# Scores of a top-32 attention contracted over 128 rows with keys masked for eight heads, instead of over 32 rows with keys masked for two

**Profiler page.** The page is one execution under the profiler, slowest core; times in us unless marked ns, Lnnn a source line. Parts: engine busy times, 40 slices in busy tenths (PEclk is TensorE's granted clock), DMA queues, the critical chain, the costliest instruction groups (busy, mean ns, idle before and its releaser), DMA issues. The chain is left out here.

```text
span 2384.1 us, 37855 instructions
## 1 busy us (share of the span) xinstructions
PE 1941.4 (81%) x9332; PEld 1165.6 (49%) x9333; DVE 1390.0 (58%) x4508; ACT 812.4 (34%) x1709; POOL 667.6 (28%) x895
## 2 busy tenths in 40 slices
PE   5979997599998166989898888988887655999990
PEld 4855555367666123444444444444433343676760
DVE  3544443544443412888878879697989924444445
ACT  1224442011111021655555555555555521111110
POOL 2321110122322102242425252424343410333321
PEclk9999997699999556565656665566665557999995
DMA  8300002000000430000000000000002031111103
GB/s 276 99 10 10 9 9 107 31 33 32 32 33 29 151 100 0 5 1 6 1 5 0 5 0 5 0 1 4 0 6 107 1 115 58 33 33 33 33 29 108
DMA packets 57858, 92.52 MB, mean 39 GB/s; under 512 B 5968, under 2 KB 47760, under 8 KB 57232
## 3 DMA queue, kind: packets, MB, share of 16 engines
q1 hardware_dynamic: 36592, 57.50, 6.9%
q0 software_dynamic: 7488, 20.46, 2.7%
q10 hardware_dynamic: 13664, 13.38, 1.9%
HBM read 74.81 MB, written 16.52 MB: 38 GB/s over the span
## 5 line engine op out<-in xcount | busy, mean ns | idle before, releaser
L1230 POOL TENSOR_TENSOR c_prob<-c_kept,c_prob 128x512 f32<-128x512 f32 x128 | 162.5, 1269 | 588.3 <-ACT c_prob L1716 588.3
L1844 DVE MATCH_REPLACE8 w_up<-c_top,w_up 128x256 f32<-128x256 f32 x768 | 308.3, 409 | 0.7 <-issue 0.4
L2265 PE MATMUL e_u<-w_up,e_xgT 128*128 x624 | 286.1, 602 | 1.9 <-DVE e_xgT L2325 1.4
L1840 DVE MAX8 c_top<-w_up 128x8 f32<-128x256 f32 x768 | 285.7, 413 | 0.8 <-DVE c_top L1840 0.2
L2286 PE MATMUL e_yb<-w_down,e_hidT 128*128 x1248 | 282.5, 380 | 1.1 <-DVE e_hidT L2333 1.1
L2315 ACT ACTIVATE e_hid<-e_raw 128x512 f32<-128x512 f32 x156 | 98.3, 630 | 529.8 <-DVE e_raw L2345 529.8
L2286 PEld LDWEIGHTS e_yb<-w_down,e_hidT 128*128 128x128 f32 x1248 | 231.6, 190 | 30.3 <-issue 2.5
L1416 PE MATMUL c_s<-c_kz,c_qT 32*128 32x512 f32 x256 | 222.2, 962 | 13.7 <-ACT c_kz L1639 12.2
L1426 PE MATMUL c_t<-ident,c_prob 128*128 128x128 f32 x512 | 131.9, 407 | 92.8 <-POOL c_prob L1230 92.6
L1426 PEld LDWEIGHTS c_t<-ident,c_prob 128*128 128x128 f32 x512 | 84.3, 202 | 229.3 <-POOL c_prob L1230 175.6
L2345 DVE TENSOR_TENSOR e_raw<-e_u,r_bias_up 128x512 f32<-128x512 f32 x156 | 107.9, 692 | 147.7 <-PE e_u L2265 147.7
(11 more groups left out here) (309 smaller groups left out, 3175.6 us busy)
## 6 DMA issues: line engine op xcount, KB each, us to landing
w_up<-in_L_up SPq DMA_DIRECT2D x16, 1024.0 KB, 13.6
w_down<-in_L_down SPq DMA_DIRECT2D x16, 1024.0 KB, 12.0
r_bias_up<-in_L_b_up SPq DMA_DIRECT2D x2, 4096.0 KB, 18.3
k_rows<-ys ACTq DMA_DIRECT2D x32, 256.0 KB, 2.9
c_cT<-in_ctxT SPq DMA_DIRECT2D x16, 256.0 KB, 2.7
x_rows<-x_all SPq DMA_DIRECT2D x2, 2048.0 KB, 8.3
x_all<-in_x ACTq DMA_DIRECT2D x1, 2048.0 KB, 13.7
e_bias_down<-in_L_b_down SPq DMA_DIRECT2D x2, 1024.0 KB, 4.3
```

Of the source, the lines that this page charges most:

```text
L1230: nc.gpsimd.tensor_tensor(prob[:, u % 2, :, :], kept[:, u % 2, :, :], prob[:, u % 2, :, :], ALU.subtract).then_inc(c_p_ready, 1)
L1840: nc.vector.max(top8[:, u % 2, h, r, :], src[h]).then_inc(top_step, 1)
L1844: last = nc.vector.match_replace(rest[:, u % 2, r % 2, h, :], top8[:, u % 2, h, r, :], src[h], NEG)
L2265: last = nc.tensor.matmul(up_bank[c][:, :], xgT[:, k, :], g.w_up[:, bass.ds(at, 512)], start=k == 0, stop=k == KC - 1)
```

**Old kernel.**

| what | value |
|---|---|
| median of 3 runs | 2390.02 us (2374.71 to 2392.7) |
| profiled execution, its own time | 2385.86 us |
| span of the profile | 2384.1 us |
| mean granted TensorE clock | 0.761 |
| TensorE busy | 1941.4 us (81%) |
| VectorE busy | 1390.0 us (58%) |
| ScalarE busy | 812.4 us (34%) |
| GpSimd busy | 667.6 us (28%) |

**Task.**

```python
# x: (8, 256, 256); ctx: (8, 256, 256); two post-norm layers
# layer 0: x = LN(x + state-space mixer(x)); x = LN(x + causal cross attention(x, ctx), 16 heads)
#          x = LN(x + top-2 of 8 experts(x))
# layer 1: x = LN(x + self attention(x), 16 heads); x = LN(x + L1_xattn(x, ctx)); x = LN(x + top-2 of 8 experts(x))

def L1_xattn(query, ctx, Wq, bq, Wk, bk, Wv, bv, Wo, bo):    # 16 heads of 16
    q = split_heads(query @ Wq.T + bq)
    k = split_heads(ctx @ Wk.T + bk)
    v = split_heads(ctx @ Wv.T + bv)
    scores = jnp.einsum('bhqd,bhkd->bhqk', q, k) / 4.0
    top_scores, top_idx = jax.lax.top_k(scores, 32)
    w = jax.nn.softmax(top_scores, axis=-1)
    top_v = take_along_axis(v, top_idx)
    out = jnp.einsum('bhqk,bhqkd->bhqd', w, top_v)
    return merge_heads(out) @ Wo.T + bo
```

**Modification.** The score of a unit contracts over all 128 partitions: the queries of eight heads are the stationary operand, and the keys are masked so that only one head's 16 rows are not zero. There are therefore eight masked copies of the keys per half (`kz` has eight slots instead of two), written by eight ScalarE instructions instead of two; the copies live in the space of the down weights of experts 6 and 7. The down weights of these two experts are loaded later, at the start of the second layer's routing instead of at the start of the paired attention.

```diff
--- before.py
+++ after.py
@@ -308,6 +308,7 @@
                 for h in range(2):
                     nc.gpsimd.tensor_copy(g.causal16[:, h, :], const[:, 2 * P:3 * P])
                 nc.gpsimd.tensor_copy(g.pair_mask[:, :], const[:, 3 * P:3 * P + 2])
+                nc.gpsimd.tensor_copy(g.head_mask[:, :], const[:, 3 * P + 2:3 * P + 2 + NH // KC])
                 nc.gpsimd.tensor_copy(g.iota[:, :], const[:, 3 * P + 2 + NH // KC:-1])
                 nc.gpsimd.tensor_copy(g.row[:, :], const[:, 4 * P + 2 + NH // KC:])
                 for h in range(2):
@@ -1044,7 +1045,7 @@
         return self.tile[:, self.at - n:self.at]
 
 
-def paired_attention(nc, a, g, ws, wc, here, there, prefetch):
+def paired_attention(nc, a, g, ws, wc, here, there, beyond, prefetch):
 
 
 
@@ -1102,7 +1103,7 @@
         c_xT = core.sb("c1_xT", [P, KC, S])
         cT = core.sb("c1_cT", [P, KC, S])
         qT = core.sb("c1_qT", [P, KC, S])
-        kz = core.sb("c1_kz", [P, KC, 2, S])
+        kz = beyond.take(KC * HALF * S).rearrange("p (m h s) -> p m h s", m=KC, h=HALF)
         c_val = core.sb("c1_val", [P, QT, NH * WIDE])
         scores = core.sb("c1_scores", [P, 2, 2, S])
         kept = core.sb("c1_kept", [P, 2, 2, S])
@@ -1114,7 +1115,7 @@
         c_ctx = core.sb("c1_ctx", [P, QT, D])
         c_ctxT = core.sb("c1_ctxT", [P, KC, S])
         bq = core.sb("c1_bq_scaled", [P, KC])
-        bk = core.sb("c1_bk_masked", [P, KC, 2])
+        bk = core.sb("c1_bk_masked", [P, KC, HALF])
         c_norm = Norm(core, "c1")
         s_banks = [core.ps(f"s1_b{n}") for n in range(2)]
         c_banks = [core.ps(f"c1_s{n}") for n in range(2)]
@@ -1412,9 +1413,8 @@
                     if u % HALF == 0:
                         pe.wait_ge(c_qk_ready, i + (m + 1) * HALF)
                     wait_reuse(pe, c_s_read, i + u - 1)
-                    rows = slice(32 * j, 32 * j + 32)
-                    nc.tensor.matmul(fold(c_banks[u % 2][:, :], 2), qT[rows, m, qt * P:(qt + 1) * P],
-                                     kz[rows, m, :, :], start=True, stop=True).then_inc(c_s_ps, 1)
+                    nc.tensor.matmul(fold(c_banks[u % 2][:, :], 2), qT[:, m, qt * P:(qt + 1) * P],
+                                     kz[:, m, 2 * j:2 * j + 2, :], start=True, stop=True).then_inc(c_s_ps, 1)
 
                 def c_turn(i, u):
 
@@ -1635,9 +1635,9 @@
                     act.wait_ge(c_qk_ps, j + (m + 1) * HALF)
                     wait_reuse(act, c_s_ps, j + (m + 1) * HALF - STEP)
                     nc.scalar.activation(qT[:, m, :], j_bank[:, 0:S], ACT.Identity, bias=bq[:, m:m + 1], scale=c_scale)
-                    for h in range(2):
+                    for h in range(HALF):
                         last = nc.scalar.activation(kz[:, m, h, :], j_bank[:, S:2 * S], ACT.Identity,
-                                                    bias=bk[:, m, h:h + 1], scale=g.pair_mask[:, h:h + 1])
+                                                    bias=bk[:, m, h:h + 1], scale=g.head_mask[:, h:h + 1])
                     last.then_inc(c_qk_ready, HALF)
 
                 def values(j, v_ps, av_ps, val, v_ready):
@@ -1850,7 +1850,7 @@
                     s_maximum(0, d // 4, d % 4)
                 dve.wait_ge(wc.loaded, wc.loads)
                 for m in range(KC):
-                    last = nc.vector.tensor_scalar(bk[:, m, :], g.pair_mask[:, :], wc.bk[:, m:m + 1], None, ALU.mult)
+                    last = nc.vector.tensor_scalar(bk[:, m, :], g.head_mask[:, :], wc.bk[:, m:m + 1], None, ALU.mult)
                 last.then_inc(bk_ready, 1)
                 for d in range(4):
                     s_maximum(STEP, 0, d)
@@ -2522,6 +2522,7 @@
         self.causal16 = core.sb("causal16", [P, 2, P], BF16)
         self.causalT16 = core.sb("causalT16", [P, 2, P], BF16)
         self.pair_mask = core.sb("pair_mask", [P, 2])
+        self.head_mask = core.sb("head_mask", [P, NH // KC])
         self.iota = core.sb("iota", [P, P])
         self.row = core.sb("row", [P, 1])
         self.minus_half = core.sb("minus_half", [P, QT])
@@ -2602,6 +2603,7 @@
         experts(nc, a, g, 0, x_rows[0], ys[0], out)
         with ExitStack() as second:
             here, there = Carve(g.w_up, 0, 6 * KC * U), Carve(g.w_up, 6 * KC * U, E * KC * U)
+            beyond = Carve(g.w_down, 6 * UC * D, E * UC * D)
             ws = Weights(Core(nc, second), a, "s1", mats=(("wq", "L1_wq"), ("wk", "L1_wk"), ("wv", "L1_wv")),
                          place=here)
             wc = Weights(Core(nc, second), a, "c1", mats=(("wq", "L1_wqT"), ("wk", "L1_wkT"),
@@ -2610,11 +2612,11 @@
 
             def prefetch(sp, which):
                 if which == "down":
-                    g.load_down(sp, a["L1_down"], range(E))
+                    g.load_down(sp, a["L1_down"], range(6))
                 else:
                     g.load_up(sp, a["L1_up"], range(6))
 
-            paired_attention(nc, a, g, ws, wc, here, there, prefetch)
+            paired_attention(nc, a, g, ws, wc, here, there, beyond, prefetch)
         experts(nc, a, g, 1, x_rows[1], ys[1], out)
 
 
@@ -2633,6 +2635,7 @@
 
         def load_rest(sp):
             g.load_up(sp, a["L1_up"], range(6, E))
+            g.load_down(sp, a["L1_down"], range(6, E))
 
         logit_phase(nc, a, g, f"l{layer}", w, r, x_rows, load_rest if layer == 1 else None)
         place_phase(nc, g, f"t{layer}", r)
```

**Effect.** Change in run time: -2.7%.

| | kernel before | changed kernel |
|---|---|---|
| median | 2391.18 us (4 runs, 2374.71 to 2392.7) | 2324.84 us (4 runs, 2317.96 to 2327.86) |
| span of the profile | 2384.1 us | 2324.8 us |
| mean granted TensorE clock | 0.761 | 0.831 |

The ratio of the changed kernel to the kernel before is 0.9734, with a 95% interval of 0.9685 to 0.9783: 2.7% faster. The forecast was 2340 us, with a range of 2285 to 2405.

What follows compares the result with a forecast made beforehand. TensorE and VectorE were taken to share the limit in the paired attention, with the top-32 selection as VectorE's floor. Sum: 2390 - 65 (waits for score copies) + 15 (key copies) = 2340 us, range 2285 to 2405 us.

Steps and rivals of the forecast that it cites:

- The clock does not follow busy time alone: Paired attention: TensorE fully busy was granted 0.50 during mostly 32-row and 1-row matmuls, 0.84 ten microseconds later after 128-row ones.
- Stage clock from 0.6 to about 0.8: Paired attention: 128-row scores, in a quarter of TensorE's busy time, raise its granted clock from 0.6 to about 0.8.
- Four times the rows do not lengthen a score: Paired attention scores on TensorE: four times the rows should not lengthen a score, since the columns stay the same.
- About 65 of 81 us of VectorE's waits for score copies go away: Paired attention: the higher clock removes about 65 of about 81 us that VectorE waits for score copies.
- The key copies cost 15 us: ScalarE writes keys eight times instead of twice, 54 us more work; bursts of 3.4 us before score copies, charged 15 us.
- Lost overlap: All-row scores cannot run beside 32-row matmuls: 0.6 to 1.1 us in some six of sixteen units, from TensorE's slack.
- The clock stays near 0.6, about 2430 us: Self-attention's 32-row matmuls hold the clock; 38 us lost overlap and key bursts turn critical; slower by over 1%: chance 0.17.
- The later loads of down weights cost nothing: The two later loads of down weights have the whole routing to land; the sum charges nothing for them.

**Why the prediction was right, and which of its sizes were off.**

The main cause: the scores of the top-32 attention now use all 128 rows of the array instead of 32, and TensorE is granted more clock for it. In the attention stage (1000 to 1700 us) the granted clock went from 0.61 to 0.78, a mean of stretches at 1.2 and at 2.4 GHz, and matmuls that were not edited went with it (transposes from 407 to 342 ns). Two runs isolate it. With nothing changed in the kernel before but the rows of this one matmul, the time fell from 2384.19 to 2284.56 us, by 99.6 us; with nothing changed in the changed kernel but the rows, back to 32, it rose from 2324.84 to 2423.65 us, by 98.8 us. Against the same 2384.19 us the whole change is worth 59.3 us: the 99.6 us, less 40.3 us that came with the masked keys. Of these, 36.0 us are the six more ScalarE copies in each half batch, by a run without them. The gain of 66 us in the table goes by another median of the kernel before, 2391.18 us; the two medians differ by less than single runs of that kernel do (2374 to 2393 us).

Point by point:

- **The clock does not follow busy time alone.** Right. The forecast read it from one stretch of 10 us in which TensorE was busy without a break at a clock of 0.50, with mostly 32-row and 1-row matmuls, and 0.84 after 128-row ones. A run with 64-row scores showed it more plainly, with 25 us of unbroken work at 0.50. That the rise came from the 128-row matmuls just before it does not hold as a rule: in these 25 us a burst of 32 such matmuls took 3.64 us, and the clock stayed at 0.50. The Trainium skill, "TensorE: Matmul & The Clock Gate", Part 1, says that the gate sets the clock by how busy the array has been recently. The two levels of the trace agree with it; where TensorE is fully busy and stays at the lower level, the measurement decides: with nothing but the rows of one matmul changed, and TensorE less busy than before (75% of the stage instead of 88%), the stage's clock went from 0.61 to 0.84.
- **Stage clock from 0.6 to about 0.8.** Right: 0.61 to 0.78.
- **Four times the rows do not lengthen a score.** Right. A pair of score matmuls takes, most often, 1.12 us over 32 rows and 1.02 us over 128 at the upper level, 2.07 and 1.92 us at the lower one. The forecast's 1.91 us for a 32-row pair is not the usual length at the lower level: that score stood behind a 1-row matmul.
- **About 65 of 81 us of VectorE's waits for score copies go away.** This is the term that was mis-sized, twice. The 81 us were scaled up from 600 us of the stage; the whole stage has 67.7 us. And only one of VectorE's waits was counted. In the changed kernel the waits for score copies fell by 29.3 us only (67.7 to 38.4), because the key copies stand in the way. In the kernel before with 128-row scores and its two key copies they fell by 58.9 us (67.7 to 8.8), close to what was said, but VectorE's waits for the residual sums that the norms need fell by 41.7 us as well (81.1 to 39.4). That chain of transposes, projection and copies also stands in TensorE's order, which is the likely reason. Together that is 100.6 us, and with the wait for the self-attention's scores (38.8 to 36.5) 102.9 us, against the 101.2 us between the spans of the profiles. The residual wait stood in the trace of before, at 61.2 us almost as large as the one that was used.
- **The key copies cost 15 us.** Too little: 36 us. A run of the changed kernel that renewed only two of the eight copies after the first batch took 2288.85 us instead of 2324.84. The forecast's 54 us of added ScalarE work was too much (the group of key copies went from 16.2 to 59.9 us of busy time, since copies in a row overlap a little), and so was the burst of six, 3.4 us: all eight take 3.75 us. What was too low is what a burst costs. ScalarE is idle for over a third of the stage, but the last copy of a burst stands straight before the first score over that half of the heads. TensorE's longest wait there went from 1.6 to 4.3 us, with all of the copies behind one signal, and what is queued behind the burst on ScalarE is late too. Between eight copies and two in the changed kernel, VectorE's waits for score copies went from 38.4 to 12.7 us, TensorE's waits for key copies from 25.6 to 9.2 us in the stage, and the stage's clock from 0.78 to 0.84. How the 36 us divide between these is open: no run moved the burst or gave each copy its own signal.
- **The two errors pointed opposite ways.** The rows gave about 99 us where 65 were forecast, and the keys took about 40 where 15 were. The forecast sum of -50 us came out near the measured -59 to -66 us because most of the two errors cancelled, and that is luck.
- **Lost overlap: 32-row scores run beside 32-row matmuls of other rows, scores over all rows do not.** Right as a mechanism: a 32-row score and four 32-row matmuls of other rows took 2.2 us together at the lower clock, a 64-row score and the same four 4.1 us. The Trainium skill, "TensorEngine Tiling (Array Packing)", Key Properties, says that different tiles can run matmuls in parallel and that changing the tiling mode drains the array. The trace agrees: four 32-row matmuls on two bands take the time of two, none begins beside a 64- or 128-row score in the rows that were read, and a 128-row score takes 1.02 us behind a 128-row matmul and 1.13 us behind a 1-row one. The price of the lost overlap is inside the 99 us and was not measured alone. It is the likely reason why 64 rows gained no time over 32 (2425.13 and 2423.65 us) although the stage's clock rose from 0.62 to 0.66.
- **The clock stays near 0.6, about 2430 us.** This was the strongest way to the other side, and with 128 rows the clock did not stay there. With 64 rows it nearly did: the changed kernel with 64-row scores has the lost overlap, all key copies and a stage clock of 0.66, and took 2425.13 us. With 32-row scores and all else kept the time was 2423.65 us, close to the same figure for another reason: there the scores kept their overlap, and what came with the keys made the 39 us alone.
- **The later loads of down weights cost nothing.** Right as far as it shows: with them, the new place of the keys and two copies, the kernel took 2288.85 us, within 5 us of one that has neither (2284.56).

**What to carry to other kernels.**

Read the granted clock beside the busy share of TensorE. A stage that is 88% busy at 0.6 with few rows in use can gain from a matmul over more rows, filled with zeros, at the same columns, and everything else that TensorE runs there gains with it. Measure it at all 128 rows: here 64 lost the overlap and gained no time. Price what fills the rows by where it stands and not by how idle its engine is: a burst behind one signal, just ahead of a matmul that others wait for, here took 36 of the 99 us back. And when TensorE becomes faster, add up all waits of the limiting engine that hang on it, not only the largest.

**What the runs showed of the hardware that was not expected.**

- Going from 32 to 64 rows in the scores raised the stage's granted clock from 0.62 to 0.66 and no more, and from 64 to 128 rows from 0.66 to 0.78. Whether the rows are counted one by one, or a matmul over the whole array counts for more, these runs do not tell.
- The clock did not depend on how many rows of the keys hold zeros. With keys not zero in 16 of 128 rows and with keys not zero in 64 of 128 it was 0.849 and 0.851, at 2288.85 and 2284.56 us. The queries, the stationary operand, were not zeroed in either.
- A score, a pair of matmuls in float32, most often took 1.02 us where the matmul before it used the same rows (128 after 128), and 1.12 to 1.13 us where it did not (32 after 128, 128 after 1), at the upper clock. At the lower one it was 1.92 against 2.07 us.
- With 64-row scores ten runs of one kernel fell into two groups, two near 2396 us at a mean clock of 0.785 and eight from 2422 us at 0.770 to 0.775. What decides between them is open.
- The effect of the rows and the cost that came with the keys simply added up: the rows gave 99.6 us with two key copies and 98.8 us with eight. Each of the two is known to about 12 us, so a dependence smaller than that would not show.
